# Two of the first layer's three PSUM banks share one ReLU and one low-half operation, and the ReLU goes ahead of the features' copies

## The chip, the cores and the metric

The kernel runs on 1 core of one Trainium2 chip. The metric is the device time of one execution in microseconds (us), the median of 3 runs. All times below are of that kind, or of one profiled execution where that is said.

## The reference

One graph attention layer over 6250 nodes with 64 features and 200,000 edges sorted by destination of the sum (`src` is the index the sums run over). Cut to what is computed:

```python
h = maximum(layernorm(x), 0)                               # [6250, 64]
e = concatenate([h[row], h[col]], -1)                      # [200000, 128], row = src, col = dst
g1 = lrelu(einsum('ef,hgf->heg', e, gate_w1))              # 4 heads x 64 hidden
alpha = lrelu(einsum('heg,hog->heo', g1, gate_w2))         # 4 x E x 1
a = node_vec[col] * exp(alpha)
inv = 1 / segment_sum(a, row) + 1e-16
m1 = lrelu(einsum('ef,hgf->heg', e, msg_w1))               # 4 heads x 128 hidden
beta = lrelu(einsum('heg,hog->heo', m1, msg_w2))           # 4 x E x 64
out = x + mean over heads of segment_sum(a * inv[row] * beta, row)
```

`lrelu(v)` is `v` for positive values and `0.2 v` for the others.

## The kernel before

**Preparation (the first 0.41 ms).** The edges are sorted and padded so that each group of 256 edges belongs to one block of 128 nodes, while the layer norm and the weights are prepared. This part of the kernel is not touched by the change, apart from the name of the PSUM tensor it uses.

**The main loop.** It runs over 830 groups of 256 edges (`GROUP`), in a hardware loop of 6 steps per iteration (`SLOTS`); the first and last steps are written out. Each engine has its own instruction stream, in an order written out by hand in its own function `step`, and the engines meet only through counting semaphores. A leaky ReLU in front of a linear map is written as a linear part (`lin_*` weights, made ahead) and a ReLU part. In the step of group g:

- TensorE (`pe`): `features(g+2)` picks the features of both ends of the edges into `ps_x` or `ps_e` (lines 1112 and 1114). `layer1(g+1)` computes 6 x 128 hidden values of 256 edges into three PSUM banks `ps_a0`, `ps_a1`, `ps_a2` (`PAIRS` = 3; lines 1125 to 1127, 18 matmuls in all): bank 0 holds the gates, banks 1 and 2 the messages. `layer2(g)` goes from the hidden values to `ps_b` (lines 1144, 1152 and 1133 to 1135), and `segment(g-2)` sums the edges into nodes (lines 1171 and 1172).
- ScalarE (`act`): ReLU of bank 0 of group g+1 into `hid_hi` (fp16, line 560), `high(g-2)` (line 575), `exponentials(g-1)` (line 581), `copy_feat(g+2)` (one copy of 512 columns, line 564, and two of 256 columns on 64 partitions, line 567), ReLU of bank 1 and of bank 2 of group g+1 (line 560), and `scaled` (line 602).
- VectorE (`dve`): `leaky(g-1)` (line 970), `compare(g+3)` (line 921), `add_up` (938), `low` (954), `weights` (945), `leaving` (961), and `relu_low` for each of the three banks of group g+1: the part of the ReLU that fp16 has lost, into `hid_lo` (line 927).
- GpSimd gathers rows by indirect DMA (line 436) and multiplies (line 443); SyncE loads blocks and places.

**Semaphores around the change.** `s_l1` counts finished banks of `layer1`; a ReLU waits for its own bank. `s_hids` counts ReLUs, and a `relu_low` waits for its ReLU. `s_hid` counts `relu_low`s: `layer1` of the next group writes a bank only when `relu_low` of this bank has ended, and `layer2` reads `hid_lo` after it. `s_feat` counts `copy_feat`s: `layer1(g+2)`, which TensorE runs in its step g+1, waits for `copy_feat(g+2)`, which ScalarE runs in its step g. This wait stands ahead of the first bank's matmuls (line 1119), and the wait for `s_hid` right behind it (line 1122), both before the first instruction of line 1125.

Of the kernel before, what the change touches and what calls it, by code (L numbers as in the profile page):

```python
# [11 lines left out]
ACT = mybir.ActivationFunctionType  # L12
# [3 lines left out]
P = 128  # L16
NEG_SLOPE = 0.2
EPS = 1e-5
GROUP = 256
# [24 lines left out]
def gnn_preln_kernel(nc, x, src, dst, node_vec, gate_w1, gate_w2, msg_w1, msg_w2, out):  # L44
# [23 lines left out]
    PAIRS = HID_CHUNKS // 2  # L68
# [14 lines left out]
    with ExitStack() as ctx:  # L83
        def sb(name, shape, dt):
            return ctx.enter_context(nc.sbuf_tensor(name, shape, dt))

        def ps(name, shape, dt=F32):
            return ctx.enter_context(nc.psum_tensor(name, shape, dt))

        def sem(name):  # L90
            return ctx.enter_context(nc.semaphore(name))
# [86 lines left out]
        hid_hi = sb("hid_hi", [P, 2, PAIRS, 2, GROUP], F16)  # L178
        expa = sb("expa", [P, 2, TILES, HEADS], F32)
        hid_lo = sb("hid_lo", [P, 2, PAIRS, 2, GROUP], F16)  # L180
# [11 lines left out]
        inv = key[0][:, 0:3 * BLOCKS * HEADS].rearrange("p (k b h) -> p k b h", b=BLOCKS, h=HEADS)  # L192
        empty = key[0][:, 3 * BLOCKS * HEADS:(3 * HEADS + 1) * BLOCKS]

        ps_a = [ps(f"ps_a{c}", [P, 2, GROUP]) for c in range(PAIRS)]
        ps_x = ps("ps_x", [P, 2, GROUP])
        ps_b = ps("ps_b", [P, TILES, 512])
        ps_s_bank = ps("ps_s", [P, 512])
# [3 lines left out]

        ps_f = [ps_x, ps_e[:, :].rearrange("p (a g) -> p a g", a=2)]
        ps_pos = ps_s_bank[:, P:P + 64]
        ps_a_flat = [ps_a[c][:, :, :].rearrange("p a g -> p (a g)") for c in range(PAIRS)]
        ps_x_flat = ps_x[:, :, :].rearrange("p a g -> p (a g)")
        ps_w = [bank.rearrange("p (a e) -> p a e", a=2) for bank in (ps_x[:, 0, :], ps_x[:, 1, :], ps_e[:, 0:2 * P])]
        ps_w2 = ps_e[:, 2 * P:2 * P + VALS]
# [53 lines left out]
        s_l1 = sem("s_l1")  # L262
        s_hid = sem("s_hid")
        s_hids = sem("s_hids")
# [39 lines left out]
        def index(i, u):  # L304
            return i * SLOTS + u

        def fixed(g):
            return isinstance(g, int)
# [161 lines left out]
        def _(act):  # L470
# [80 lines left out]
            for bank in range(KEY_BANKS):  # L551
                a, z = bank * 512, min((bank + 1) * 512, T)
# [1 line left out]
                act.activation(place_t[:, a // P:z // P, :].rearrange("p b t -> p (b t)"), ps_k[bank][:, 0:z - a],  # L554
                               ACT.Copy).then_inc(s_place, 1)

            def relu(g, s, c):

                act.wait_ge(s_l1, g * PAIRS + c + 1)
                act.activation(hid_hi[:, s, c, :, :], ps_a[c][:, :, :], ACT.Relu).then_inc(s_hids, 1)  # L560

            def copy_feat(g, s, f):
                act.wait_ge(s_x, g + 1)
                act.activation(feat[:, f, 0:2, :], ps_f[s][:, :, :], ACT.Copy)
                for part in range(2):
                    half = slice(part * D, (part + 1) * D)
                    last = act.activation(feat[half, f, 2, :], ps_f[s][half, part, :], ACT.Copy)
                last.then_inc(s_feat, 1)

            def high(g, s):  # L570

                act.wait_ge(s_weighed, g + 1)
                if not (fixed(g) and g < 2):
                    act.wait_ge(s_seg, g - 1)
                act.activation(vals_hi[:, s, :, :], vals[:, s, :, :], ACT.Copy).then_inc(s_high, 1)  # L575

            def exponentials(g, s):
                act.wait_ge(s_beta, g + 1)
                if not (fixed(g) and g < 2):
                    act.wait_ge(s_wgt, g - 1)  # L580
                act.activation(expa[:, s, :, :], beta[:, s, :, VALS:VALS + HEADS], ACT.Exp,
                               scale=power[:, 5:6].bitcast(F32)).then_inc(s_expa, 1)

            def step(g, u):

                s = u % 2
                more = not (fixed(g) and g + 1 >= RUN)
                if more:
                    relu(g + 1, 1 - s, 0)
                if not (fixed(g) and g < 2):  # L590
                    high(g - 2, s)
                if not (fixed(g) and g < 1):
                    exponentials(g - 1, 1 - s)
                if not (fixed(g) and g + 2 >= RUN):
                    copy_feat(g + 2, s, (u + 2) % 3)
                if more:
                    relu(g + 1, 1 - s, 1)
                    relu(g + 1, 1 - s, 2)
                act.wait_ge(s_l2, g + 1)
                if not (fixed(g) and g < 1):  # L600
                    act.wait_ge(s_beta, g)
                act.activation(scaled[:, :, :], ps_b[:, :, 0:VALS + HEADS], ACT.Copy,  # L602
                               scale=NEG_SLOPE).then_inc(s_scaled, 1)

            copy_feat(0, 0, 0)
            copy_feat(1, 1, 1)
            for c in range(PAIRS):
                relu(0, 0, c)
            for g in HEAD:
                step(g, g % SLOTS)  # L610
            with act.Fori(1, LOOPS) as i:
# [2 lines left out]
            for g in TAIL:  # L614
                step(g, g % SLOTS)
# [13 lines left out]
        def _(dve):  # L629
# [291 lines left out]
                dve.tensor_scalar(pick[:, u % 2, :], place_bc[:, u, :], iota_col[:, 0:1], None,  # L921
                                  ALU.is_equal).then_inc(s_pick, 1)

            def relu_low(g, s, c):

                dve.wait_ge(s_hids, g * PAIRS + c + 1)
                dve.scalar_tensor_tensor(hid_lo[:, s, c, :, :].rearrange("p a g -> p (a g)"), ps_a_flat[c], 0.0,  # L927
                                         hid_hi[:, s, c, :, :].rearrange("p a g -> p (a g)"),
                                         ALU.max, ALU.subtract).then_inc(s_hid, 1)

            def add_up(g, blk):
# [41 lines left out]
            def step(i, u):  # L973

                g = index(i, u)
                s = u % 2
                begun = not (fixed(g) and g < 1)
                if begun:
                    leaky(g - 1, 1 - s)
                if not (fixed(g) and g < 3):  # L980

                    blk = dve.value_load(blk_row[0:1, bass.ds(g - 3, 1)], min_val=0, max_val=BLOCKS)
                if not (fixed(g) and g + 3 >= RUN):
                    compare(g + 3, i + (u + 3) // SLOTS, (u + 3) % SLOTS)
                if not (fixed(g) and g < 3):
                    add_up(g - 3, blk)
                if not (fixed(g) and g < 2):
                    low(g - 2, s)
                if begun:
                    weights(g - 1, 1 - s, (u - 1) % SLOTS)  # L990
                    leaving(g - 1, 1 - s)
                if not (fixed(g) and g + 1 >= RUN):
                    for c in range(PAIRS):
                        relu_low(g + 1, 1 - s, c)

            for g in range(3):
                compare(g, 0, g)
            for c in range(PAIRS):
                relu_low(0, 0, c)
            for g in HEAD:  # L1000
                step(g // SLOTS, g % SLOTS)
            with dve.Fori(1, LOOPS) as i:
# [4 lines left out]
            g = RUN - 1  # L1007
# [37 lines left out]
        def _(pe):  # L1045
# [72 lines left out]
            def layer1(g, f):  # L1118
                pe.wait_ge(s_feat, g + 1)
                for c in range(PAIRS):  # L1120
                    if not (fixed(g) and g < 1):
                        pe.wait_ge(s_hid, g * PAIRS + (c - PAIRS + 1))
                    for k in range(2):
                        o = ps_a[c][:, k, :]
                        pe.matmul(o, w1_src[:, 2 * c + k, :], feat[:, f, 0, :], start=True, stop=False)  # L1125
                        pe.matmul(o, w1_dst[:, 2 * c + k, :], feat[:, f, 1, :], start=False, stop=False)  # L1126
                        last = pe.matmul(o, w1_lo[:, 2 * c + k, :], feat[:, f, 2, :], start=False, stop=True)  # L1127
                    last.then_inc(s_l1, 1)
# [8 lines left out]
            def layer2(g, s, f):  # L1137
                if not (fixed(g) and g < 1):
                    pe.wait_ge(s_beta, g)
                for t in range(TILES):  # L1140
                    o = ps_b[:, t, 0:VALS + HEADS]
                    cols = slice(t * P, (t + 1) * P)
                    for part, w in enumerate((lin_src, lin_dst, lin_lo)):
                        pe.matmul(o, feat[:, f, part, cols], w[:, :], start=(part == 0), stop=False,  # L1144
                                  skip_group_check=True)
                pe.wait_ge(s_hid, g * PAIRS + 1)
                for t in range(TILES):
                    cols = slice(t * P, (t + 1) * P)
                    for k in range(2):
                        w = w2_hi[:, VALS + k * HEADS:VALS + (k + 1) * HEADS]  # L1150
                        for x in (hid_hi, hid_lo):
                            pe.matmul(ps_b[:, t, VALS:VALS + HEADS], x[:, s, 0, k, cols], w, start=False, stop=False,  # L1152
                                      skip_group_check=True)
                for h in range(HEADS):
                    if h % 2 == 0:
                        pe.wait_ge(s_hid, g * PAIRS + (h // 2 + 2))
                    for t in range(TILES):
                        cols = slice(t * P, (t + 1) * P)
                        last = split(ps_b[:, t, h * D:(h + 1) * D], hid_hi[:, s, 1 + h // 2, h % 2, cols],
                                     hid_lo[:, s, 1 + h // 2, h % 2, cols], (w2_hi, w2_lo), h * D, (h + 1) * D,  # L1160
                                     stop=(h == HEADS - 1))
                last.then_inc(s_l2, 1)
# [63 lines left out]
```

## Time and profile before

| | |
|---|---|
| time, median of 3 runs | 4062.99 us (4062.77 to 4063.01) |
| the profiled execution's own time | 4063.09 us |
| its span, first to last instruction | 4061.3 us |
| steps of the main loop | 830 |
| TensorE matmul busy over the span | 3678.8 us (91%) |
| VectorE busy | 3823.0 us (94%) |
| ScalarE busy | 3537.8 us (87%) |
| GpSimd busy | 3016.5 us (74%) |

A busy share is an average over the preparation and the main loop; in the preparation VectorE sorts and TensorE does little, and in the main loop it is the other way round. A matmul in the profile has a modelled end and overlaps the next ones: matmuls that start 0.11 us apart are each shown as 0.27 us long. Engine PE is the matmul, PEld the weight load ahead of it.

### The profile page before, as it was taken

The numbers are of one execution on the slowest core, as the hardware profiler recorded it, in microseconds if no ns is written. First come the engines' busy times: TensorE is split into PE (matmuls) and PEld (weight loads), VectorE is DVE, ScalarE is ACT, GpSimd is POOL, SyncE is SP. The second block draws the span as 40 slices with busy tenths as digits, with TensorE's granted clock in tenths as the row PEclk, the third lists the DMA queues.
The fourth block names the chain that finished last, engine by engine and source line by source line (L and its number), as shares of the span: only waits on it lengthen the run. The fifth ranks groups of instructions, "written<-read, shape, count | busy, mean of one in ns | idle before, by whom it ended". The sixth has DMA issues, their size and how long they took to land.

```text
span 4061.3 us, 165448 instructions
## 1 busy us (share of the span) xinstructions
PE 3678.8 (91%) x52605; PEld 3379.6 (83%) x52605; DVE 3823.0 (94%) x8135; ACT 3537.8 (87%) x7957; POOL 3016.5 (74%) x3336
## 2 busy tenths in 40 slices
PE   1211999999999999999999999999999999999996
PEld 0211899999999999999999999999999999999995
DVE  8999899999999999999999999999999999999998
ACT  8432899999999999999999999999999999999996
POOL 0000788888888888888888888888888888888884
PEclk9555999999999999999999999999999999999998
DMA  1030222222222222222222222222222222222232
GB/s 38 0 30 9 47 38 38 39 37 38 38 38 38 37 38 38 38 38 38 39 38 38 38 38 38 37 38 38 38 38 37 39 38 38 38 38 39 38 38 30
DMA packets 323696, 147.04 MB, mean 36 GB/s; under 512 B 187338, under 2 KB 296851, under 8 KB 323667
## 3 DMA queue, kind: packets, MB, share of 16 engines
q0 software_dynamic: 53120, 55.35, 11.8%
q1 hardware_dynamic: 270226, 91.36, 10.5%
q8 instruction: 12, 0.20, 0.0%
q14 instruction: 18, 0.14, 0.0%
q10 hardware_dynamic: 320, 0.00, 0.0%
HBM read 140.59 MB, written 5.33 MB: 36 GB/s over the span
## 4 chain that ended last, share of the span: by engine, by line
PE 90%; DVE 7%; ACT 2%; issue 0%; DMA 0%; SPq 0%; POOL 0%; POOLq 0%; DVEq 0%; ACTq 0%
PE ps_b L1144 14%; PE ps_a L1125 13%; PE ps_a L1126 13%; PE ps_a L1127 13%; PE ps_s L1171 7%; PE ps_b L1133 5%; PE ps_s L1172 5%; PE ps_b L1135 5%; PE ps_b L1134 5%; PE ps_b L1152 4%; DVE key L699 3%; DVE key L700 3%; PE ps_e L1112 1%; PE ps_x L1112 1%; PE ps_e L1114 1%; PE ps_x L1114 1%
## 5 line engine op out<-in xcount | busy, mean ns | idle before, releaser
L436 POOL DMA_INDIRECT rows<-node_d,idx x1660 | 1631.4, 983 | 402.8 <-issue 395.0
L927 DVE SCALAR_TENSOR_TENSOR hid_lo<-ps_a,hid_hi 128x512 f16<-128x512 f32 x2490 | 1634.8, 685 | 151.9 <-ACT hid_hi L560 151.9
L560 ACT ACTIVATE hid_hi<-ps_a 128x512 f16<-128x512 f32 x2490 | 1396.9, 595 | 252.7 <-PE ps_a L1127 231.3
L1125 PE MATMUL ps_a<-feat,w_src 128*128 128x256 f16 x4980 | 1358.6, 273 | 0.9 <-DVE hid_lo L927 0.4
L1126 PE MATMUL ps_a<-feat,w_dst 128*128 128x256 f16 x4980 | 1358.6, 273 | 0.0
L1127 PE MATMUL ps_a<-feat,w_lo 128*128 128x256 f16 x4980 | 1358.5, 273 | 0.0
L443 POOL TENSOR_TENSOR vals<-beta,vals 128x512 f32<-128x512 f32 x830 | 956.3, 1152 | 204.3 <-DVE vals L945 117.0
L427 POOL COPY idx<-sdst 128x2 int32 (+1 forms) x830 | 424.9, 512 | 357.0 <-DVE sdst L910 352.7
L1135 PE MATMUL ps_b<-w_hi,hid_lo 128*128 128x64 f16 x6640 | 666.8, 193 | 0.0
L1134 PE MATMUL ps_b<-w_lo,hid_hi 128*128 128x64 f16 x6640 | 666.1, 193 | 0.0
L1133 PE MATMUL ps_b<-w_hi,hid_hi 128*128 128x64 f16 x6640 | 665.5, 192 | 0.0
L1135 PEld LDWEIGHTS ps_b<-w_hi,hid_lo 128*128 128x128 f16 x6640 | 587.3, 98 | 0.0
L1134 PEld LDWEIGHTS ps_b<-w_lo,hid_hi 128*128 128x128 f16 x6640 | 586.6, 98 | 0.0
L954 DVE TENSOR_TENSOR vals_lo<-vals,vals_hi 128x524 fp32r<-128x524 f32 x830 | 579.5, 698 | 6.5 <-ACT vals_hi L575 6.2
L1133 PEld LDWEIGHTS ps_b<-w_hi,hid_hi 128*128 128x128 f16 x6640 | 583.1, 98 | 0.0
L970 DVE TENSOR_TENSOR beta<-ps_b,scaled 128x520 f32<-128x520 f32 x830 | 572.9, 690 | 1.1 <-ACT scaled L602 1.1
L1127 PEld LDWEIGHTS ps_a<-feat,w_lo 128*128 128x128 f16 x4980 | 487.7, 98 | 56.8
L575 ACT ACTIVATE vals_hi<-vals 128x524 fp32r<-128x524 f32 x830 | 524.1, 631 | 6.3 <-POOL vals L443 6.3
L1125 PEld LDWEIGHTS ps_a<-feat,w_src 128*128 128x128 f16 x4980 | 487.7, 98 | 49.3 <-DVE hid_lo L927 0.9
L1126 PEld LDWEIGHTS ps_a<-feat,w_dst 128*128 128x128 f16 x4980 | 487.7, 98 | 47.3
L1171 PE MATMUL ps_s<-vals_hi,leave 128*128 128x262 f32 x1660 | 508.5, 326 | 7.7 <-DVE vals_lo L954 5.1
L602 ACT ACTIVATE scaled<-ps_b 128x520 f32<-128x520 f32 x830 | 506.7, 610 | 2.2 <-PE ps_b L1135 2.1
(198 smaller groups left out, 7868.8 us busy)
## 6 DMA issues: line engine op xcount, KB each, us to landing
place_bc<-place_d SPq DMA_DIRECT2D x830, 64.0 KB
rows<-node_d,idx POOLq DMA_INDIRECT x1660
hblk<-hsrc_d SPq DMA_DIRECT2D x830, 32.0 KB
node_d<-node SPq DMA_DIRECT2D x1, 1625.0 KB, 21.0
hsrc_d<-node SPq DMA_DIRECT2D x2, 800.0 KB, 20.8
out_dram<-xc SPq DMA_DIRECT2D x1, 1024.0 KB
splace<-in_src_dram SPq DMA_DIRECT2D x1, 768.0 KB
sdst<-in_dst_dram SPq DMA_DIRECT2D x1, 768.0 KB
```

What stands on the lines that cost most here:

```text
L436: pool.indirect_dma_start(out=rows[:, u, t, :], out_offset=None, in_=node_d, in_offset=bass.IndirectOffsetOnAxis(ap=idx[:, u, t:t + 1], ax ...
L443: pool.tensor_tensor(vals[:, s, :, 0:VALS].rearrange("p t (h d) -> p t h d", d=D), beta[:, s, :, 0:VALS].rearrange("p t (h d) -> p t h d", ...
L560: act.activation(hid_hi[:, s, c, :, :], ps_a[c][:, :, :], ACT.Relu).then_inc(s_hids, 1)
L927: dve.scalar_tensor_tensor(hid_lo[:, s, c, :, :].rearrange("p a g -> p (a g)"), ps_a_flat[c], 0.0, hid_hi[:, s, c, :, :].rearrange("p a g ...
L954: dve.tensor_tensor(vals_lo[:, s, :, :], vals[:, s, :, :], vals_hi[:, s, :, :].bitcast(F32), ALU.subtract).then_inc(s_vals, 1)
L1125: pe.matmul(o, w1_src[:, 2 * c + k, :], feat[:, f, 0, :], start=True, stop=False)
L1126: pe.matmul(o, w1_dst[:, 2 * c + k, :], feat[:, f, 1, :], start=False, stop=False)
L1127: last = pe.matmul(o, w1_lo[:, 2 * c + k, :], feat[:, f, 2, :], start=False, stop=True)
L1133: pe.matmul(o, x_hi, hi[:, a:b], start=False, stop=False, skip_group_check=True)
L1134: pe.matmul(o, x_hi, lo[:, a:b], start=False, stop=False, skip_group_check=True)
L1135: return pe.matmul(o, x_lo, hi[:, a:b], start=False, stop=stop, skip_group_check=True)
L1171: pe.matmul(ps_s[:, :], leave[:, s, t, :], vals_hi[:, s, t, :], start=(t == 0), stop=False)
```

## The change

The three tensors `ps_a0` to `ps_a2` become one tensor `ps_all` of three banks. `UNITS` names two units: bank 0, and banks 1 and 2 together. ReLU and `relu_low` run once per unit, so on 512 and on 1024 columns. The ReLU of the second unit waits until both banks are written, and stands ahead of `copy_feat(g+2)` in ScalarE's step. The waits of `layer1` and `layer2` follow the new counts: bank 1 of the next group now waits for the operation on banks 1 and 2.

```diff
-        ps_a = [ps(f"ps_a{c}", [P, 2, GROUP]) for c in range(PAIRS)]
+        ps_all = ps("ps_all", [P, PAIRS, 2 * GROUP])
+        ps_a = [ps_all[:, c, :].rearrange("p (a g) -> p a g", a=2) for c in range(PAIRS)]
...
+        UNITS = (slice(0, 1), slice(1, PAIRS))
...
-            def relu(g, s, c):
-                act.wait_ge(s_l1, g * PAIRS + c + 1)
-                act.activation(hid_hi[:, s, c, :, :], ps_a[c][:, :, :], ACT.Relu).then_inc(s_hids, 1)
+            def relu(g, s, n):
+                act.wait_ge(s_l1, g * PAIRS + UNITS[n].stop)
+                act.activation(hid_hi[:, s, UNITS[n], :, :].rearrange("p c a g -> p (c a g)"),
+                               ps_all[:, UNITS[n], :].rearrange("p c e -> p (c e)"), ACT.Relu).then_inc(s_hids, 1)
...
                     exponentials(g - 1, 1 - s)
+                if more:
+                    relu(g + 1, 1 - s, 1)
                 if not (fixed(g) and g + 2 >= RUN):
                     copy_feat(g + 2, s, (u + 2) % 3)
-                if more:
-                    relu(g + 1, 1 - s, 1)
-                    relu(g + 1, 1 - s, 2)
                 act.wait_ge(s_l2, g + 1)
...
-            def relu_low(g, s, c):
-                dve.wait_ge(s_hids, g * PAIRS + c + 1)
-                dve.scalar_tensor_tensor(hid_lo[:, s, c, :, :].rearrange("p a g -> p (a g)"), ps_a_flat[c], 0.0,
-                                         hid_hi[:, s, c, :, :].rearrange("p a g -> p (a g)"),
+            def relu_low(g, s, n):
+                dve.wait_ge(s_hids, g * len(UNITS) + n + 1)
+                dve.scalar_tensor_tensor(hid_lo[:, s, UNITS[n], :, :].rearrange("p c a g -> p (c a g)"),
+                                         ps_all[:, UNITS[n], :].rearrange("p c e -> p (c e)"), 0.0,
+                                         hid_hi[:, s, UNITS[n], :, :].rearrange("p c a g -> p (c a g)"),
                                          ALU.max, ALU.subtract).then_inc(s_hid, 1)
...
             def layer1(g, f):
                 pe.wait_ge(s_feat, g + 1)
                 for c in range(PAIRS):
-                    if not (fixed(g) and g < 1):
-                        pe.wait_ge(s_hid, g * PAIRS + (c - PAIRS + 1))
+                    if c < len(UNITS) and not (fixed(g) and g < 1):
+                        pe.wait_ge(s_hid, (g - 1) * len(UNITS) + c + 1)
...
-                pe.wait_ge(s_hid, g * PAIRS + 1)
+                pe.wait_ge(s_hid, g * len(UNITS) + 1)
...
-                    if h % 2 == 0:
-                        pe.wait_ge(s_hid, g * PAIRS + (h // 2 + 2))
+                    if h == 0:
+                        pe.wait_ge(s_hid, g * len(UNITS) + 2)
```

## Rows read from the trace of the kernel before

**Rows 1.** The page: chain that ended last, by engine.

```profile
PE 90%; DVE 7%; ACT 2%; issue 0%; DMA 0%; SPq 0%; POOL 0%; POOLq 0%; DVEq 0%; ACTq 0%
```

**Rows 2.** Stretches: us; busy (x) of PE, PEld, DVE, ACT, POOL; clock; DMA; GB/s.

```profile
1000.00:2000.00 1000.00, 1000.00 (x14525) 920.97 (x14523) 951.55 (x2077) 927.29 (x2077) 837.54 (x923) 1.00 0.23 38
426.00:433.00 7.00, 3.71 (x56) 3.04 (x54) 2.50 (x5) 2.88 (x7) 1.98 (x2) 1.00 0.24 57
433.40:438.00 4.60, 4.57 (x27) 3.56 (x28) 4.18 (x10) 3.94 (x10) 3.98 (x5) 0.63 0.25 44
```

**Rows 3.** The same view, line 1112 alone (PE, PEld): one matmul per step.

```profile
444.00:4009.00 3565.00, 233.68 (x822) 79.32 (x822) 1.00 0.23 38
```

**Rows 4.** Waits from 480 to 4050 us: waiter, releaser, us, times, longest.

```profile
ACT hid_hi L560 <- PE ps_a L1127: 226.3, 811, 0.3
```

**Rows 5.** Timeline, TensorE, one step: start us, duration us.

```profile
2001.40 0.27 PE L1125 MATMUL ps_a<-feat,w_src 128*128 128x256 f16 x1
...
2001.95 0.27 PE L1127 MATMUL ps_a<-feat,w_lo 128*128 128x256 f16 x1
...
2003.26 0.27 PE L1127 MATMUL ps_a<-feat,w_lo 128*128 128x256 f16 x1
...
2005.63 0.28 PE L1114 MATMUL ps_e<-ident_h,rows 128*128 128x128 f16 x2
2005.74 0.27 PE L1125 MATMUL ps_a<-feat,w_src 128*128 128x256 f16 x1
...
2006.40 0.27 PE L1125 MATMUL ps_a<-feat,w_src 128*128 128x256 f16 x1
```

**Rows 6.** Timeline, ScalarE, the same step.

```profile
2002.26 0.60 ACT L560 ACTIVATE hid_hi<-ps_a 128x512 f16<-128x512 f32 x1 [0.27 <-PE ps_a L1127]
2002.75 0.63 ACT L575 ACTIVATE vals_hi<-vals 128x524 fp32r<-128x524 f32 x1
...
2003.47 0.58 ACT L564 ACTIVATE feat<-ps_x 128x512 f16<-128x512 f32 x1
2003.95 0.76 ACT L567 ACTIVATE feat<-ps_x 64x256 f16<-64x256 f32 x2
2004.73 1.09 ACT L560 ACTIVATE hid_hi<-ps_a 128x512 f16<-128x512 f32 x2
2005.70 0.61 ACT L602 ACTIVATE scaled<-ps_b 128x520 f32<-128x520 f32 x1
```

**Rows 7.** Groups by line: count, busy us, mean ns, idle before.

```profile
L567 ACT ACTIVATE feat<-ps_x 64x256 f16<-64x256 f32 x830 | 309.4, 373 | 4.8
L564 ACT ACTIVATE feat<-ps_x 128x512 f16<-128x512 f32 x415 | 242.9, 585 | 2.9 <-PE ps_x L1114 2.9
L527 ACT ACTIVATE acc<-zero 128x13050 f32<-128x13050 f32 x1 | 11.1, 11080 | 0.0
```

**Rows 8.** Timeline, the written-out first steps, where TensorE did wait.

```profile
424.94 0.75 ACT L567 ACTIVATE feat<-ps_e 64x256 f16<-64x256 f32 x2
...
425.84 0.27 PE L1125 MATMUL ps_a<-feat,w_src 128*128 128x256 f16 x1 [0.43 <-ACT feat L567]
...
426.35 1.29 DVE L927 SCALAR_TENSOR_TENSOR hid_lo<-ps_a,hid_hi 128x512 f16<-128x512 f32 x2 [0.66 <-ACT hid_hi L560]
...
427.10 0.28 PE L1125 MATMUL ps_a<-feat,w_src 128*128 128x256 f16 x1 [0.44 <-DVE hid_lo L927]
```

**Rows 9.** Timeline, VectorE: a step, then the one at the loop's end.

```profile
2004.12 0.42 DVE L961 TENSOR_TENSOR leave<-iota_row,splace 128x256 fp32r<-128x256 f32 x1
2004.45 0.68 DVE L927 SCALAR_TENSOR_TENSOR hid_lo<-ps_a,hid_hi 128x512 f16<-128x512 f32 x1
...
2006.57 0.69 DVE L970 TENSOR_TENSOR beta<-ps_b,scaled 128x520 f32<-128x520 f32 x1
2007.18 0.29 DVE L921 TENSOR_SCALAR pick<-place_bc,iota_col 128x256 f16<-128x256 bf16 x1
...
2011.78 0.28 DVE L921 TENSOR_SCALAR pick<-place_bc,iota_col 128x256 f16<-128x256 bf16 x1 [0.18 <-issue]
```

More of the change, by code:

```diff
@@ L204, in gnn_preln_kernel @@
         ps_pos = ps_s_bank[:, P:P + 64]
-        ps_a_flat = [ps_a[c][:, :, :].rearrange("p a g -> p (a g)") for c in range(PAIRS)]
+        ps_a_flat = [ps_all[:, c, :] for c in range(PAIRS)]
+        UNITS = (slice(0, 1), slice(1, PAIRS))
         ps_x_flat = ps_x[:, :, :].rearrange("p a g -> p (a g)")
@@ L606, in _ @@
             copy_feat(1, 1, 1)
-            for c in range(PAIRS):
-                relu(0, 0, c)
+            for n in range(len(UNITS)):
+                relu(0, 0, n)
             for g in HEAD:
@@ L992, in step @@
                 if not (fixed(g) and g + 1 >= RUN):
-                    for c in range(PAIRS):
-                        relu_low(g + 1, 1 - s, c)
+                    for n in range(len(UNITS)):
+                        relu_low(g + 1, 1 - s, n)
             for g in range(3):
                 compare(g, 0, g)
-            for c in range(PAIRS):
-                relu_low(0, 0, c)
+            for n in range(len(UNITS)):
+                relu_low(0, 0, n)
             for g in HEAD:
```

## The prediction, made before the changed kernel was run

> **What bounds the kernel now.** I read the chain of waits first. TensorE holds 90% of the chain that ended last [rows 1], so the question is what sets TensorE's pace in the main loop. The table of stretches answers it: in 1000 us taken from the loop TensorE is busy for 1000.00 us at clock 1.00, while VectorE has 951.55 and ScalarE 927.29 us [rows 2]. Line 1112 has one matmul per step, and 822 of them stand in 3565 us, so a step is 3565 / 822 = 4.337 us [rows 3]. The reader is to see that this is the sum of TensorE's own matmuls and nothing else. From the first matmul of `layer1` to that of the next group the timeline has 2005.74 - 2001.40 = 4.34 us, without a wait between [rows 5].
>
> It follows at once that an operation less on ScalarE or VectorE can bring nothing in these 822 steps. ScalarE's wait for line 1127, 226.3 us in 811 times [rows 4], is slack of an engine that is ahead. What is left to work out is whether the new order makes TensorE wait.
>
> **What the change takes away.** On ScalarE the ReLUs of banks 1 and 2 become one. The pair now takes 1.09 us and one alone 0.60, so the second starts 0.49 us after the first [rows 6]. The same spacing of 0.49 us lies between bank 0's ReLU and line 575 [rows 6]. One operation of 1024 columns costs the extra columns only. From 256 to 512 columns the copies go from 373 to 585 ns, 0.83 ns a column [rows 7]; 512 more are 0.43 us, so the operation takes 1.03 us and its follower starts 0.49 + 0.43 = 0.92 us after it. The one activation of 13050 columns bears the slope out: (11080 - 585) / (13050 - 512) is 0.84 ns a column, again 0.43 us [rows 7]. No row has an operation across two PSUM banks. The bounds I keep are 0.92 us and, for an operation that gains nothing, the 0.49 + 0.49 = 0.98 us of two; below 0.92 I see no row. I take 0.92, since two shapes give the same slope. The merge saves some 0.06 us of ScalarE's time and, by the like sum (one takes 0.68, two take 1.29, so they are 0.61 apart, against 0.52 for 512 more columns below) [rows 8, 9], about as much on VectorE; neither is on TensorE's path.
>
> **What the change moves.** The ReLU of 1024 columns stands ahead of `copy_feat(g+2)`, so the three copies, which `layer1(g+2)` waits for, come after it. I follow that chain through one step, in the times of the timeline.
>
> 1. The last matmul of `layer1(g+1)` starts at 2003.26 and is over at 2003.26 + 0.27 = 2003.53 [rows 5]. The ReLU of bank 0 started 0.04 us after the end of its bank's last matmul (2001.95 + 0.27 = 2002.22, then 2002.26) [rows 5, 6]. So the joint ReLU starts at 2003.57. ScalarE is free from 2003.47 on, where the copy starts now [rows 6], so it waits 0.10 us for TensorE.
> 2. Its follower, the copy of line 564, starts at 2003.57 + 0.92 = 2004.49.
> 3. Line 567 starts 2003.95 - 2003.47 = 0.48 us later, and its two copies take 0.76 us [rows 6]: they end at 2004.49 + 0.48 + 0.76 = 2005.73. Now they end at 2004.71, which is 1.03 us ahead of the first matmul of the next `layer1` at 2005.74.
> 4. That matmul needs `s_feat`. TensorE did once wait for exactly this pair of waits in the first steps: line 567 ended at 424.94 + 0.75 = 425.69 and the first matmul came at 425.84, 0.15 us later (0.14 with the digits the rows round off) [rows 8]. So it starts at 2005.73 + 0.14 = 2005.87, not 2005.74.
>
> That is 0.13 us late, and it is not made up. The late `layer1` ends 0.13 us later, the joint ReLU starts from its end, and so on: TensorE and ScalarE now form a closed loop, `layer1`, ReLU, copies, `layer1`, of (2003.57 - 2001.40) + 0.92 + 0.48 + 0.76 + 0.14 = 4.47 us. TensorE's own work of 4.34 us fits beneath it. With the rounding of the rows I put the excess at 0.12 to 0.13 us, and take 0.125. Over 822 steps: 0.125 x 822 = 103 us. In the few written-out steps and in the preparation I count nothing; there other things wait, and single stalls are of 0.4 us [rows 8].
>
> The ends of this term: a release as short as the other one on the same line, where TensorE waited for `relu_low` alone (426.35 + 0.69 = 427.04, then 427.10, 0.06 us) [rows 8], gives 0.04 to 0.05 us a step, some 35 us. The ReLU at 0.98 us adds 0.06 x 822 = 49 us, 152 in all.
>
> The Trainium skill has a rule against this change (Perfetto Trace Analysis, "Optimizing Scalar/DVE Operations"): grouping into larger operations helps if the engine is saturated, and where it is not but leaves gaps on another engine, operations should be broken up so that work is done sooner. The rows agree as to the case, ScalarE at 927 us of 1000 and TensorE at 1000 [rows 2]; by that rule the grouping should not pay, as in the sum. Its page on ScalarE (ScalarE: Activation LUTs, "What ACT_TABLE_LOAD costs") prices an activation without pointer operands at 186 ns and 0.833 ns a column, which is 613 ns for 512 columns, where the trace has 585; for 1024 it makes 1039, as an estimate. With that in place of 1.03 us the sum would be 8 us longer.
>
> **What the change adds on VectorE's side.** Bank 1 of the next `layer1` now waits for `relu_low` of both banks. Until now it waited for its own half. The first `relu_low` starts at 2004.45, the next operation can start 0.61 us later, at 2005.06 [rows 9], when the joint ReLU (over at 2003.57 + 1.03 = 2004.60) is long there. Between line 961's 256 columns (0.42 us) and line 970's 520 (0.69) a column costs 1.02 ns [rows 9], so 512 more cost 0.52 us: it takes 0.68 + 0.52 = 1.20 us (two operations would take 1.29) and ends at 2006.26; with 0.06 us of release, 2006.32. Bank 1's first matmul is at 2006.40 now [rows 5] and at 2006.53 with the delay. So nothing is added, by 0.2 us. At the loop's end VectorE's line 921 comes 0.26 us later than in the other steps (2011.78 after 2010.91, against 2007.18 after 2006.57: 0.87 less 0.61) [rows 9], where 2010.91 is 2006.57 and one step. If all of that reached the joint `relu_low`, bank 1 would be 0.05 us late once in 6 steps (2006.32 + 0.26 against 2006.53), and 0.14 with an operation of 1.29 us: 137 times that is 7 to 19 us. I count nothing, because this branch can be passed while VectorE waits for `scaled`. `scaled` itself starts at about 2005.75 instead of 2005.70 [rows 6], ends at 2006.36, and VectorE is ready for line 970 at 2005.06 + 0.61 + 0.52 = 2006.19, so line 970 starts ahead of its present 2006.57. Behind the stalled matmul all of TensorE's queue waits, `layer2` and `segment` too, and through them the other engines, which all have slack.
>
> **The sum.** The profiled execution took 4063.09 us itself (span 4061.3), 0.1 us from the median 4062.99. 4063 + 103 = 4166; I round to 4165 us, 2.5% slower.
>
> **The rivals.**
>
> - *The short release* (10%). The two semaphores of the first matmul could cost 0.06 us in the loop as one does. For it: 0.06 us is measured. Against it: it is for one wait, and the row with both shows 0.14. Time 4063 + 35 = 4098 us.
> - *VectorE as a second brake* (12%). The wait of bank 1 for both halves comes late at the loop's end, or the operation of 1024 columns gains nothing. Time 4165 + 7 to 19, with the longer ReLU up to 4230 us; middle 4190. Against it: 0.2 us of room.
> - *The copies still fit* (4%, the other side: no change). If the copies end 0.13 us earlier than I reckon, the closed loop is no longer than TensorE's own work, and the time stays at 4063 us. The joint ReLU would have to release its follower after 0.79 us instead of 0.92, the second bank costing 0.30 us rather than 0.43. The point from which this decides is 0.79 us. For it is only that no row shows such an operation; the slope of the rows is against it.
> - *Faster* (1%). There is no idle time of TensorE in 822 steps that could go; the stalls of 0.43 and 0.44 us in the first steps [rows 8] are the most that the ends could give, and 1 us isn't seen.
> - *The clock falls* (2%). With a pause in every step the granted clock might leave 1.00. Around the two stalls of the first steps it is 1.00 from 426 to 433 us although TensorE was busy for 3.71 of 7 us; it is 0.63 from 433.4 to 438 us, behind a much longer pause [rows 2]. A pause of 0.13 us is much shorter than the ones at full clock. At 1.2 GHz the 18 matmuls of `layer1` alone, at 0.11 us now, would add 2 us a step, over 1600 us in all. The Trainium skill (Perfetto Trace Analysis, "Matmul Optimizations") says that TensorE scales its power with its use, so matmuls should run back to back; the trace agrees for the long pause.
>
> **How the numbers follow.** The forecast has 71%, its own range 4145 to 4185. A measurement of this kernel tells about 0.2%, 8 us, from no change. Slower by more than that: 71 + 10 + 12 + 2 = 95%; within it 4%; faster 1%. The range for 8 in 10 goes from the short release, 4098, to the brake with its middle and a little more, 4200.
>
> **What would show it.** A step of 4.46 us: between 444 and 4009 us some 799 matmuls of line 1112 instead of 822. The ReLU with 1024 columns at 1.03 us and a `relu_low` at 1.20. ScalarE's copies after it and ending some 0.14 us ahead of the first matmul of `layer1`. TensorE's matmul share stays near full, since the modelled end of line 1114 (2005.63 and 0.28, so 2005.91) [rows 5] hides a first matmul at 2005.87; the stall must be read from the weight loads, line 1125, where idle time released by line 567 appears once a step. It would be wrong if that wait is absent, if the clock is below 1.00, or if the waits name VectorE's line 927.

## The result, and the profile after

The changed kernel takes 4165.4 us, median of 4 runs (4165.25 to 4165.46), against 4063.0 us (4 runs, 4062.77 to 4063.38). The ratio is 1.0252, with a 95% interval of 1.0234 to 1.027: 2.5% slower, as forecast (4165 us). The profiled execution has a span of 4163.6 us, against 4061.3.

Busy time per engine from the page of the kernel before, then from that of the kernel after, with the start of its chain of waits:

```profile
PE 3678.8 (91%) x52605; PEld 3379.6 (83%) x52605; DVE 3823.0 (94%) x8135; ACT 3537.8 (87%) x7957; POOL 3016.5 (74%) x3336
...
PE 3781.6 (91%) x52605; PEld 3373.2 (81%) x52605; DVE 3860.7 (93%) x7305; ACT 3570.7 (86%) x7127; POOL 2989.2 (72%) x3336
...
PE 90%; DVE 7%; ACT 3%; issue 0%; DMA 0%; POOL 0%; POOLq 0%; DVEq 0%; SPq 0%; ACTq 0%
```

Neither the shares nor the chain say that TensorE waits. It is as busy as before (91%) and holds the same 90% of the chain. ScalarE and VectorE have 830 instructions fewer each and a like share. One number does give a hint: the same 52605 matmuls are now given 3781.6 - 3678.8 = 102.8 us more of busy time, which is the whole loss, while their weight loads take no longer (3373.2 against 3379.6 us).

The table of stretches, first the same 1000 us of the loop as in [rows 2], then the same view over 444 to 4009 us for line 1117 alone (line 1112 of before, one matmul per step), as in [rows 3]:

```profile
1000.00:2000.00 1000.00, 1000.00 (x14135) 893.32 (x14132) 935.21 (x1795) 910.37 (x1794) 806.65 (x897) 1.00 0.21 37
...
444.00:4009.00 3565.00, 226.32 (x799) 76.84 (x799) 1.00 0.21 37
```

The clock is at 1.00 here too, and TensorE again "busy" for 1000.00 us. But 14135 matmuls stand in the stretch where 14525 stood, 2.7% fewer, and the weight loads fall from 920.97 to 893.32 us. A step is 3565 / 799 = 4.462 us; it was 4.337. The busy share does not fall, as the modelled ends of the matmuls cover a pause of 0.13 us; the count does.

Now the chain, followed in one step as the forecast did. The timeline of the kernel after, TensorE and its weight loads:

```profile
2001.20 0.28 PE L1130 MATMUL ps_all<-feat,w_src 128*128 128x256 f16 x1
...
2003.06 0.27 PE L1132 MATMUL ps_all<-feat,w_lo 128*128 128x256 f16 x1
...
2005.32 0.21 PEld L1119 LDWEIGHTS ps_e<-ident_h,rows 128*128 128x128 f16 x2
...
2005.43 0.28 PE L1119 MATMUL ps_e<-ident_h,rows 128*128 128x128 f16 x2
...
2005.65 0.10 PEld L1130 LDWEIGHTS ps_all<-feat,w_src 128*128 128x128 f16 x1
2005.66 0.28 PE L1130 MATMUL ps_all<-feat,w_src 128*128 128x256 f16 x1
```

and ScalarE in the same step:

```profile
2003.09 0.29 ACT L586 ACTIVATE expa<-beta,power 128x8 f32<-128x8 f32 x1
2003.37 1.02 ACT L564 ACTIVATE hid_hi<-ps_all 128x1024 f16<-128x1024 f32 x1
2004.29 0.59 ACT L569 ACTIVATE feat<-ps_x 128x512 f16<-128x512 f32 x1
2004.77 0.76 ACT L572 ACTIVATE feat<-ps_x 64x256 f16<-64x256 f32 x2
2005.56 0.60 ACT L606 ACTIVATE scaled<-ps_b 128x520 f32<-128x520 f32 x1
```

`layer1` runs from 2001.20; its last matmul is over at 2003.06 + 0.27 = 2003.33, and the joint ReLU starts at 2003.37. It releases the copies after 0.92 us (2004.29). These end at 2004.77 + 0.76 = 2005.53, and the next `layer1` starts at 2005.66, 0.13 us later. Each start follows closely on the end before it, and the loop closes on itself: 2005.66 - 2001.20 = 4.46 us. That these starts are tied to those ends, and do not only stand beside them, is what the experiments test. In [rows 5, 6] the copies were over 1.03 us before they were needed.

In a listing by line that keeps the forms apart, the weight load that stands at the wait in the kernel before, then the two joint operations and that weight load in the kernel after:

```profile
L1125 PEld LDWEIGHTS ps_a<-feat,w_src 128*128 128x128 f16 x4980 | 487.7, 98 | 49.3 <-DVE hid_lo L927 0.9 <-ACT feat L567 0.8
...
L564 ACT ACTIVATE hid_hi<-ps_all 128x1024 f16<-128x1024 f32 x830 | 850.2, 1024 | 4.2 <-PE ps_all L1132 4.1
...
L931 DVE SCALAR_TENSOR_TENSOR hid_lo<-ps_all,hid_hi 128x1024 f16<-128x1024 f32 x830 | 1004.3, 1210 | 3.9 <-ACT hid_hi L564 3.9
...
L1130 PEld LDWEIGHTS ps_all<-feat,w_src 128*128 128x128 f16 x4980 | 485.1, 97 | 163.3 <-ACT feat L572 3.4 <-DVE hid_lo L931 1.9
```

The weight engine idles 163.3 us ahead of line 1130; in the kernel before the same column had 49.3 us. The difference of 114 us is 0.14 us a step, of which the stall of 0.125 us is the most. The profile names the releaser of only 3.4 us of it. The pause is short: from the end of the weight load of line 1119, at 2005.53, to 2005.65 it is 0.12 us, and in the list of waits of the loop no entry has a mean under 0.2 us. In `e8_copy_more` below, where the pause is longer, the same list names the copies in every step. So a list of waits that says nothing of a short stall is no proof against it.

### The profile page after: what moved, and what is told of

It is laid out like the page before. It is cut to its first block, busy times and chain, and to the rows that moved or that the text cites. A ratio compares the mean times of both kernels' runs of the same rounds, so it can differ in the third digit from the quotient of the medians.

```text
span 4163.6 us, 159708 instructions
## 1 busy us (share of the span) xinstructions
PE 3781.6 (91%) x52605; PEld 3373.2 (81%) x52605; DVE 3860.7 (93%) x7305; ACT 3570.7 (86%) x7127; POOL 2989.2 (72%) x3336
## 4 chain that ended last, share of the span: by engine, by line
PE 90%; DVE 7%; ACT 3%; issue 0%; DMA 0%; POOL 0%; POOLq 0%; DVEq 0%; SPq 0%; ACTq 0%
PE ps_all L1130 16%; PE ps_b L1149 13%; PE ps_all L1132 13%; PE ps_all L1131 13%; PE ps_s L1176 6%; PE ps_b L1138 5%; PE ps_s L1177 5%; PE ps_b L1139 5%; PE ps_b L1140 5%; PE ps_b L1157 4%; DVE key L703 3%; DVE key L704 2%; PE ps_x L1117 1%; PE ps_e L1117 1%; PE ps_x L1119 1%; PE ps_e L1119 1%
## 5 line engine op out<-in xcount | busy, mean ns | idle before, releaser
L564 ACT ACTIVATE hid_hi<-ps_all 128x512 f16<-128x512 f32 x1660 | 1346.0, 811 | 305.1 <-PE ps_all L1132 305.0
L931 DVE SCALAR_TENSOR_TENSOR hid_lo<-ps_all,hid_hi 128x512 f16<-128x512 f32 x1660 | 1503.2, 945 | 5.1 <-ACT hid_hi L564 5.1
L1130 PE MATMUL ps_all<-feat,w_src 128*128 128x256 f16 x4980 | 1364.8, 274 | 3.9 <-ACT feat L572 2.2
L1131 PE MATMUL ps_all<-feat,w_dst 128*128 128x256 f16 x4980 | 1358.3, 273 | 0.0
L1132 PE MATMUL ps_all<-feat,w_lo 128*128 128x256 f16 x4980 | 1358.2, 273 | 0.0
L431 POOL COPY idx<-sdst 128x2 int32 (+1 forms) x830 | 393.9, 475 | 357.1 <-DVE sdst L914 352.8
L1130 PEld LDWEIGHTS ps_all<-feat,w_src 128*128 128x128 f16 x4980 | 485.1, 97 | 163.3 <-ACT feat L572 3.4
L959 DVE TENSOR_TENSOR vals_lo<-vals,vals_hi 128x524 fp32r<-128x524 f32 x830 | 592.4, 714 | 12.3 <-ACT vals_hi L580 3.9
L1132 PEld LDWEIGHTS ps_all<-feat,w_lo 128*128 128x128 f16 x4980 | 487.4, 98 | 57.3
L1131 PEld LDWEIGHTS ps_all<-feat,w_dst 128*128 128x128 f16 x4980 | 487.9, 98 | 45.7
```

What stands on the lines that cost most here:

```text
L564: act.activation(hid_hi[:, s, UNITS[n], :, :].rearrange("p c a g -> p (c a g)"), ps_all[:, UNITS[n], :].rearrange("p c e -> p (c e)"), ACT ...
L931: dve.scalar_tensor_tensor(hid_lo[:, s, UNITS[n], :, :].rearrange("p c a g -> p (c a g)"), ps_all[:, UNITS[n], :].rearrange("p c e -> p (c ...
L959: dve.tensor_tensor(vals_lo[:, s, :, :], vals[:, s, :, :], vals_hi[:, s, :, :].bitcast(F32), ALU.subtract).then_inc(s_vals, 1)
```

## The experiments

Theory A is the forecast's: the closed loop `layer1`, ReLU, copies, `layer1` through ScalarE. Rival B: VectorE, whose joint low half now releases bank 1. Rival C: the joint operations themselves, across two PSUM banks, cost more than their columns.

**The parts, one at a time.** `e1_merged_old_order` is the changed kernel with the old order on ScalarE:

```diff
-                if more:
-                    relu(g + 1, 1 - s, 1)
                 if not (fixed(g) and g + 2 >= RUN):
                     copy_feat(g + 2, s, (u + 2) % 3)
+                if more:
+                    relu(g + 1, 1 - s, 1)
```

> The changed kernel with the copies back ahead of the joint ReLU: merging alone. Theory A (the loop layer1, ReLU, copies, layer1 on ScalarE is what costs; merging has costs of its own only where it delays a release): the joint ReLU starts where ReLU 1 started before, 2.47 us after bank 0's ReLU, takes 1.03, the joint low half 1.21, release 0.03 and 0.06; bank 1 of the next layer1 then comes 0.86 + 2.47 + 1.03 + 0.03 + 1.21 + 0.06 = 5.66 us after layer1's start, and the next layer1 but one starts 3.68 us after that, 9.34 us for two steps: 4.67 us a step, 4063 + 0.335 x 822 = 4338 us. Rival B (only the new place of the copies costs): 4063. Rival C (the joint operations cost by themselves, whatever the order): 4165.

(Rival B of this expectation is the new place of the copies; everywhere else B is VectorE, as above.)

Measured: 4345.0 us (4344.8 to 4345.5), ratio 1.0694 (1.0676 to 1.0712); 762 steps in the stretch, 4.68 us each. Here the list of waits does name the stall:

```profile
DVE hid_lo L931 <- ACT hid_hi L564: 469.9, 814, 0.7
...
PEld ps_all L1130 <- DVE hid_lo L931: 368.2, 816, 0.7
```

The joint low half waits for the joint ReLU 814 times, and TensorE's bank 1 for the joint low half 816 times. The time is 7 us above the 4338 us expected. Merging in the old order is far worse than the change itself, since the release of bank 1 now comes at the end of both. Moving the ReLU ahead is what takes that away, and it is paid for with the copies. So merging and order are not two independent edits. The two rivals fall with their numbers of 4063 and 4165 us. VectorE's release of bank 1 is a real cost in this order, as the list shows.

`e2_order_only` is the kernel before with its two separate ReLUs ahead of the copies:

```diff
+                if more:
+                    relu(g + 1, 1 - s, 1)
+                    relu(g + 1, 1 - s, 2)
                 if not (fixed(g) and g + 2 >= RUN):
                     copy_feat(g + 2, s, (u + 2) % 3)
-                if more:
-                    relu(g + 1, 1 - s, 1)
-                    relu(g + 1, 1 - s, 2)
```

> The kernel before with the two separate ReLUs moved ahead of the copies: order alone. Theory A: ReLU 1 starts 0.10 us earlier than the joint ReLU (it needs bank 1 alone), the two take 0.49 + 0.49 instead of 0.92, so the copies end at 5.69 instead of 5.73 of the same scale; the loop is 0.86 + 1.21 + 0.49 + 0.49 + 1.24 + 0.13 = 4.42 us, 0.085 over TensorE's 4.34: 4063 + 70 = 4133 us. Rival B (bank 1's wait for the joint low half on VectorE is what costs): 4063. Rival C (an operation across two PSUM banks): 4063.

Measured: 4119.7 us (4119.0 to 4121.8), ratio 1.014 (1.0123 to 1.0157). Slower, which B and C exclude, but by some 56 us and not by 70. Its timeline, ScalarE, shows where the difference lies:

```profile
2001.29 0.29 ACT L581 ACTIVATE expa<-beta,power 128x8 f32<-128x8 f32 x1
2001.48 1.07 ACT L560 ACTIVATE hid_hi<-ps_a 128x512 f16<-128x512 f32 x2
2002.43 0.60 ACT L564 ACTIVATE feat<-ps_x 128x512 f16<-128x512 f32 x1
```

The two ReLUs and the start of the copy lie 2002.43 - 2001.48 = 0.95 us apart, where the expectation had 0.49 + 0.49. The time misses by 14 us, or 0.017 us a step, and the 0.03 us too much covers that; the rows' rounding of 0.01 us a term doesn't tell more. The first ReLU starts right behind line 581 (0.19 us after it) and waits for nothing. So in this order the loop leaves TensorE already at bank 0, and goes through bank 0's ReLU and lines 575 and 581, as the expectation's 0.86 + 1.21 has it. In the changed kernel the joint ReLU starts 0.28 us after that same exponential (line 586 there), since it waits for bank 2. So merging saves 0.03 us and waits 0.09: 0.06 x 822 = 49 us, and the two kernels lie 4165.4 - 4119.7 = 46 us apart. The Trainium skill's rule that was weighed in the forecast (Perfetto Trace Analysis, "Optimizing Scalar/DVE Operations": where ScalarE or VectorE is not saturated but causes gaps on another engine, breaking its operations up may let work end sooner) agrees with these two runs: apart, in the same order, the ReLUs are 46 us better.

`e5_one_ahead` is the kernel before with only bank 1's ReLU ahead of the copies:

```diff
+                if more:
+                    relu(g + 1, 1 - s, 1)
                 if not (fixed(g) and g + 2 >= RUN):
                     copy_feat(g + 2, s, (u + 2) % 3)
                 if more:
-                    relu(g + 1, 1 - s, 1)
                     relu(g + 1, 1 - s, 2)
```

> The kernel before with the ReLU of bank 1 alone ahead of the copies and that of bank 2 behind them. Theory A: the copies end 0.49 us later than before, 0.5 us ahead of the need; bank 2's low half is over 0.4 us ahead of its bank's next matmul. Nothing on the loop: 4063 us. If any delay of the copies costs: above 4063 by up to 35.

Measured: 4063.2 us (4062.3 to 4063.6), ratio 1.000 (0.999 to 1.001). Half of the delay costs nothing, all of it costs 56 us. That is what a closed loop does that was shorter than TensorE's own work: it costs only from the point on where it is the longer one.

**Which joint operation.** `e6_relu_merged_only` has ScalarE's ReLU joint and VectorE's low halves apart, `e7_low_merged_only` the other way round; both have the new order:

```diff
# e6
+            def relu_low(g, s, c):
+                dve.wait_ge(s_hids, g * len(UNITS) + min(c, 1) + 1)
+                dve.scalar_tensor_tensor(hid_lo[:, s, c, :, :].rearrange("p a g -> p (a g)"), ps_a_flat[c], 0.0,
...
# e7
+            def relu(g, s, c):
+                act.wait_ge(s_l1, g * PAIRS + c + 1)
+                act.activation(hid_hi[:, s, c, :, :], ps_a[c][:, :, :], ACT.Relu).then_inc(s_hids, 1)
...
+                    relu(g + 1, 1 - s, 2)
```

> The changed kernel with VectorE's low halves apart again, bank 1 released by its own. Theory A: the loop on ScalarE is the same, 4165 us. Rival B (VectorE's joint operation and bank 1's wait for both): 4063.

> The changed kernel with ScalarE's ReLUs of banks 1 and 2 apart, both ahead of the copies, and VectorE's low halves joint. Theory A: as with the order alone, 4133 us. Rival B: 4165. Rival C (the ScalarE operation across two banks): 4063.

Measured: e6 4166.4 us (ratio 1.0253, 1.0235 to 1.027), the changed kernel's time; e7 4118.1 us (1.0134, 1.0117 to 1.0151), the time of the order alone. The joint low half on VectorE costs and brings nothing in this order. B falls. All of the 46 us of merging come from ScalarE's joint ReLU. C is left with nothing to explain, as the ReLU takes its 1024 ns, 0.43 us more than one bank, which is what the columns cost.

**The loop itself.** `e3_copy_less` leaves out the last of the three copies from group 3 on, so that a part of the features is stale and the kernel computes something else; `e8_copy_more` adds a copy to a spare tile:

```diff
# e3
-                for part in range(2):
+                for part in range(2 if fixed(g) and g < 3 else 1):
...
# e8
+                act.activation(spare[0:D, f, :], ps_f[s][0:D, 0, :], ACT.Copy)
                 for part in range(2):
```

> The changed kernel with the last of the three feature copies left out from group 3 on (the low part of half of the features is stale, so the output is not the reference's). Theory A: the loop of 4.47 us loses 0.38 and falls below TensorE's own 4.34: 4063 us, with a weight-load idle ahead of line 1130 back at its old size. Rivals B and C: ScalarE's copies are not in it, 4165.

> The changed kernel with a fourth feature copy of 256 columns on 64 partitions (into a spare tile) ahead of the last two. Theory A: all of its 0.38 us goes into each step, since the loop is closed: step 4.84 us, 4165 + 0.38 x 822 = 4478 us. If ScalarE has slack in the step (it idles 0.36 us ahead of bank 0's ReLU): about 4165 to 4185.

Measured: e3 4062.3 us, ratio 0.9998 (0.9988 to 1.0008): the whole loss is gone, and not more, though 0.38 us a step were taken out. The weight load of line 1117 stands 822 times in the 3565 us again. The idle time ahead of line 1130 falls to 76.4 us, though not to its old size of 49.3, as was expected. e8 took 4389.3 us, ratio 1.0802 (1.078 to 1.082): 224 us more than the changed kernel, not 313. Its timeline, ScalarE:

```profile
2004.72 0.59 ACT L570 ACTIVATE feat<-ps_x 128x512 f16<-128x512 f32 x1
2005.19 0.37 ACT L571 ACTIVATE spare<-ps_x 64x256 f16<-64x256 f32 x1
2005.46 0.77 ACT L574 ACTIVATE feat<-ps_x 64x256 f16<-64x256 f32 x2
```

The added copy is 0.37 us long but its follower starts after 0.27, and 0.27 x 822 = 222 us. So the expectation had the wrong size for the copy. What is added goes into the time in full, as a closed loop demands, although ScalarE idles 0.37 us ahead of bank 0's ReLU in that kernel. And here, with a longer pause, the list of waits does name what TensorE's matmul waits for, in each of the 754 steps from 480 to 4050 us:

```profile
PEld ps_all L1132 <- issue: 298.9, 754, 0.4
...
PE ps_all L1132 <- ACT feat L574: 171.8, 754, 0.2
```

Line 1132 is `layer1`'s first matmul in this kernel, and line 574 the copies. This is the entry that the forecast looked for in the changed kernel. (The weight load's own wait is listed as "issue", without a releaser.)

**The size of the release.** `e4_feat_wait_last` changes the order of the two waits:

```diff
-                pe.wait_ge(s_feat, g + 1)
                 for c in range(PAIRS):
                     if c < len(UNITS) and not (fixed(g) and g < 1):
                         pe.wait_ge(s_hid, (g - 1) * len(UNITS) + c + 1)
+                    if c == 0:
+                        pe.wait_ge(s_feat, g + 1)
```

> The changed kernel with the two waits ahead of layer1's first matmul in the other order: s_hid first, s_feat last, so that the late semaphore is the one on the weight load and not on the register instruction ahead of it. Theory A with the release as its own term: the release falls from 0.13 to about 0.06 us, the step from 4.462 to 4.39, the time to about 4107 (4063 + 0.055 x 822 = 4108). If the release does not depend on the order: 4165. Rival B (VectorE's joint low half): 4165.

Measured: 4163.3 us (4163.2 to 4163.6), ratio 1.0247 (1.0229 to 1.0264). The expectation was wrong: the order of the two waits changes 2 us. The timeline shows two kinds of step, ScalarE and TensorE of one and then of the next:

```profile
1999.37 0.76 ACT L572 ACTIVATE feat<-ps_e 64x256 f16<-64x256 f32 x2
...
2000.18 0.28 PE L1131 MATMUL ps_all<-feat,w_src 128*128 128x256 f16 x1
...
2003.75 0.76 ACT L572 ACTIVATE feat<-ps_x 64x256 f16<-64x256 f32 x2
...
2004.66 0.27 PE L1131 MATMUL ps_all<-feat,w_src 128*128 128x256 f16 x1
```

In the first the matmul comes 0.05 us after the copies' end (2000.13), in the second 0.15 us (2004.51). The short release is there in 131 steps, one of six; in the other 657 it is 0.01 us longer than in the changed kernel, so that almost nothing is left of the gain. The two kinds differ in the kept trace by one small instruction of TensorE's own queue, which the timeline leaves out. In the long steps of e4 it stands between the copies' end and the matmul (2004.55 to 2004.60 in the step shown), and in the changed kernel it does so in every step (2005.57 to 2005.61); in e4's short steps there is none. So the release is long where the late wait stands on an instruction of its own. So the second wait was taken to another place, in front of the second matmul of `features`, in the changed kernel (`e9_after_one_wait`) and in that with the order alone (`e10_order_one_wait`):

```diff
+                if ahead is not None:
+                    pe.wait_ge(s_hid, ahead)
                 for t in range(TILES):
                     last = pe.matmul(ps_f[u % 2][:, 1, t * P:(t + 1) * P], rows[:, u, t, 0:D].bitcast(F16), ident_h[:, :],
...
-                    if c < len(UNITS) and not (fixed(g) and g < 1):
+                    if c < len(UNITS) and not (fixed(g) and g < 1) and not (c == 0 and waited):
...
-                    features(g + 2, i + (u + 2) // SLOTS, (u + 2) % SLOTS)
+                    features(g + 2, i + (u + 2) // SLOTS, (u + 2) % SLOTS, g * len(UNITS) + 1)
```

> The changed kernel with the wait for s_hid of layer1's first matmul taken ahead, in front of the second matmul of features, where its low half is over by then; s_feat stays as the only wait in front of layer1. With the other order of the two waits the late one still stood on an instruction of its own. Theory A with the release as a term: the release falls from 0.13 to some 0.06 us, the step from 4.462 to about 4.39: 4063 + 0.055 x 822 = 4108 us. If the release is 0.13 us with one wait too: 4165.

> The same with the separate ReLUs ahead of the copies (the order alone, 4119.7 us, step 4.407). Theory A: 0.07 us less is 4.337, TensorE's own work: 4063 to 4070 us. If the release does not depend on the second wait: 4120.

Measured: e9 4120.7 us (ratio 1.0141, 1.0124 to 1.0158), e10 4064.2 us (1.0001, 0.9991 to 1.001). In e10 the loop falls under TensorE's own work: the whole loss of the order alone hung on 0.07 us of release. In e9 the time falls by 45 us, where 57 were expected. Its timeline, one step of TensorE with the copies ahead of it, then the step at the loop's end with the joint low half of VectorE:

```profile
2002.80 0.76 ACT L572 ACTIVATE feat<-ps_x 64x256 f16<-64x256 f32 x2
...
2003.62 0.28 PE L1132 MATMUL ps_all<-feat,w_src 128*128 128x256 f16 x1
...
2004.29 0.27 PE L1132 MATMUL ps_all<-feat,w_src 128*128 128x256 f16 x1
...
2011.29 1.82 DVE L931 SCALAR_TENSOR_TENSOR hid_lo<-ps_all,hid_hi 128x512 f16<-128x512 f32 x2
...
2012.40 0.28 PE L1132 MATMUL ps_all<-feat,w_src 128*128 128x256 f16 x1
...
2013.15 0.10 PEld L1132 LDWEIGHTS ps_all<-feat,w_src 128*128 128x128 f16 x1 [0.21 <-DVE hid_lo L931]
2013.16 0.28 PE L1132 MATMUL ps_all<-feat,w_src 128*128 128x256 f16 x1
```

The release is 0.06 us now (2002.80 + 0.76 = 2003.56, then 2003.62), as was expected, and no queue instruction stands in between in any step. But at the loop's end bank 1's first matmul comes 2013.16 - 2012.40 = 0.76 us after that of bank 0, where it is 2004.29 - 2003.62 = 0.67 in the other step: it waits for the joint low half, which ends at 2013.11. The list of waits has this as a new entry:

```profile
PEld ps_all L1132 <- DVE hid_lo L931: 28.6, 134, 0.3
```

134 times, once in six steps, and 134 times some 0.1 us are 12 to 13 us: the missing 12. That is the second brake of the forecast, at the loop's end on VectorE. In the changed kernel it is not reached, by a little. There, in the step shown above:

```profile
2004.40 1.81 DVE L931 SCALAR_TENSOR_TENSOR hid_lo<-ps_all,hid_hi 128x512 f16<-128x512 f32 x2
...
2006.32 0.27 PE L1130 MATMUL ps_all<-feat,w_src 128*128 128x256 f16 x1
```

The low half ends at 2006.21 and bank 1's first matmul starts at 2006.32; with 0.06 us of release, 0.05 us of room are left. An earlier `layer1` uses them up.

**The partitions of a copy.** e8 raised the question why the added copy is cheaper than its like. `e11_upper_first` swaps the two:

```diff
-                for part in range(2):
+                for part in (1, 0):
```

> The changed kernel with the two copies of 64 partitions in the other order, partitions 64 to 127 first. In the fourth-copy run a copy of partitions 0 to 63 released its follower after 0.26 us where that was on the same partitions and after 0.38 where it was on 64 to 127. If a follower on the upper half cannot overlap the one before it: the 512-column copy then releases after 0.59 instead of 0.48 us and the chain is 0.10 longer, 4250 us. If it is the change from one half to the other, or the tile: the sum stays, 4165.

Measured: 4273.8 us (4273.4 to 4274.9), ratio 1.0517 (1.05 to 1.0535). Its timeline, ScalarE:

```profile
2001.06 0.59 ACT L569 ACTIVATE feat<-ps_e 128x512 f16<-128x512 f32 x1
2001.66 0.77 ACT L572 ACTIVATE feat<-ps_e 64x256 f16<-64x256 f32 x2
2002.33 0.58 ACT L606 ACTIVATE scaled<-ps_b 128x520 f32<-128x520 f32 x1
```

The copy of partitions 64 to 127 starts 0.60 us after the one of 512 columns, where the copy of 0 to 63 came after 0.48. It doesn't overlap the end of the one before it. Nor does what follows it: the pair takes 0.77 us with two copies of some 0.38, so the copy of 0 to 63 started only when that of 64 to 127 was over. `scaled`, which follows the lower half here, starts 2002.33 - 2001.66 = 0.67 us after the pair's start; in the changed kernel, behind the upper half, it is 0.79. The chain to the end of the copies is 0.13 us longer (0.60 + 0.77 against 0.48 + 0.76), and 108 us / 822 is 0.13. The expectation had 0.10 us and 4250 us.

## Why the prediction was right, and where it was not

- *What bounds the kernel, and that nothing can be gained in the loop*: right as far as the runs go. (VectorE is near full in the main loop too, at 951.55 of 1000 us, other than the text under the first table may be read.) No experiment was faster than before by more than the measurement tells; the best, e3, e5 and e10, are at 4062 to 4064 us.
- *The joint ReLU*: 1.03 us and 0.92 us to its follower were reckoned by columns; 1.024 and 0.92 were measured. The other end of 0.98 us for two operations was itself too high: two ReLUs that wait for nothing take 0.95 (e2). The estimate from the Trainium skill's figures (ScalarE: Activation LUTs, "What ACT_TABLE_LOAD costs"), 1039 ns, is 15 ns above the 1024 of the trace.
- *Grouping*: beside the Trainium skill's rule (Perfetto Trace Analysis, "Optimizing Scalar/DVE Operations") the prediction said that the rows agree as to the case. They agree only in that ScalarE isn't saturated. There was no gap on TensorE before the change (1000.00 of 1000 us); the gap that the rule speaks of came with it.
- *The copies' end and the release*: 0.14 us from the one row of the first steps; 0.13 in the loop (2005.53 to 2005.66). That this one row of the first steps would hold in the loop was an assumption, and partly luck: the same release is 0.06 us in e9, and in e4 both lengths occur. The rival of the short release, 0.06 us, has a real mechanism, but the changed kernel has two waits at that place and the long release.
- *The sum*: 0.125 us a step, 799 steps in the stretch, 103 us. Measured: 4.462 - 4.337 = 0.125, 799, and 102.4 us. The mechanism earned this, but not the last digit: the rows gave 4.47 - 4.34 = 0.13, and 0.125 was taken as the middle of a rounding, which alone is worth 4 us. That it is this loop is shown by e3 (0.38 us less brings back 0.125 and no more), e8 (what is added counts in full, and the list names the copies), and e5 (half of the delay is free); that it isn't VectorE, by e6.
- *VectorE*: right that nothing is added (e6 has the changed kernel's time without the joint low half); 1.21 us for the joint low half, 1.20 reckoned. At the loop's end bank 1 was reckoned 0.05 us late if the whole delay reached it; it has 0.05 us of room. The brake was rightly seen as near: it appears in e9.
- *The clock*: stays at 1.00 in the loop, pause or not.
- *What would show it*: this step missed in one part. It said that idle time released by line 567 would appear ahead of the weight load once a step, and that the prediction would be wrong if that wait were absent. The idle time is there (49.3 to 163.3 us), but the profile names the copy for 3.4 us of it only. A pause of 0.12 us seems too short for the list; the one of e8 is named in every step. The count of matmuls in a stretch, which the forecast gave too, was the sign that held.
- *How merging and order share the loss* was left open by the sum, which took both together. The runs: order alone +56 us, merging in that order another +46; merging alone, in the old order, +282.

## What to carry to other kernels

Where one engine is busy without a pause, ask of each reordering on the others not what it saves but whether it closes a loop: follow the moved instruction's result to the busy engine and back, add the releases, and compare with the busy engine's own time. Below it a change is free (e5), above it all of what is added is paid in every step (e8). A count of the instructions in a fixed stretch shows such a stall where busy shares, the chain and even the list of waits do not. So does the summed busy time of the same number of matmuls, 102.8 us more here.

## What the runs showed of the hardware that was not expected

- With two waits in front of one TensorE instruction the release by the late one took 0.13 us, with one wait 0.06 us (e9). Taking one of them elsewhere gained 45 us (e9) and 56 us (e10); changing their order gained 2 us (e4), where the short release occurs in one step of six. In the loop of the changed kernel and of e4 every long release has a queue instruction between the end of the copies and the matmul; no short one of e4 or e9 has. Why one of e4's six steps has none was not tested.
- A ScalarE copy of 256 columns on partitions 0 to 63 takes 0.37 us, yet its follower starts after 0.27 us if that is on partitions 0 to 63 (e8), and after 0.38 if it is on 64 to 127. Behind the 512-column copy an operation on the upper half starts after 0.60 us instead of 0.48 (e11). In these runs an operation on the upper half overlapped neither the one before it nor the one behind it: behind it, line 567's successor started when it was over in [rows 6] too (2003.95 + 0.76 = 2004.71, then 2004.73). Why was not tested.
